# Two buffers for x instead of three, and the first x batch ahead of Wq in the load queue

**Profile.** The page is one execution under the profiler, slowest core; times in us unless marked ns, Lnnn a source line. Parts: engine busy times, 40 slices in busy tenths (PEclk is TensorE's granted clock), DMA queues, the critical chain, the costliest instruction groups (busy, mean ns, idle before and its releaser), DMA issues. The chain is left out here.

```text
span 1061.1 us, 11393 instructions; the slowest of 8 cores (1051.1 to 1061.1 us)
## 1 busy us (share of the span) xinstructions
PE 603.7 (57%) x2834; PEld 227.5 (21%) x2834; DVE 314.3 (30%) x735; ACT 262.8 (25%) x720; POOL 96.7 (9%) x101
## 2 busy tenths in 40 slices
PE   0066556713666665656566555564328678587682
PEld 0022222301222221212222112121103223232230
DVE  0011112100323223232332232323160834617405
ACT  0000011411323223333332233231003032141332
POOL 2000000100000000000000000000033306024030
PEclk9997788755666666666666666666659888897897
DMA  9975342499233333323333333223330040130101
GB/s 120 133 98 104 61 65 44 71 176 175 54 77 65 65 76 73 72 65 65 80 66 68 72 77 68 65 64 62 66 61 0 21 110 1 47 83 0 80 1 79
DMA packets 178142, 75.05 MB, mean 71 GB/s; under 512 B 165920, under 2 KB 166048, under 8 KB 178080
## 3 DMA queue, kind: packets, MB, share of 16 engines
q1 hardware_dynamic: 165248, 48.37, 23.8%
q0 software_dynamic: 12832, 25.96, 13.2%
HBM read 43.01 MB, written 8.39 MB: 48 GB/s over the span
## 5 line engine op out<-in xcount | busy, mean ns | idle before, releaser
L503 ACT ACTIVATE p<-psc,konst 128x384 bf16<-128x384 f32 x272 | 155.5, 576 | 350.4 <-PE psc L491 339.5
L571 PE MATMUL po<-pt,vt 128*64 128x128 bf16 x408 | 63.0, 288 | 182.1 <-DMA pt<-p16n 181.9
L485 PE MATMUL psc<-maskq,ident 128*128 128x384 bf16 x272 | 105.0, 422 | 35.9 <-ACT p L503 31.0
L608 PE MATMUL pwo<-w16o,ao 128*128 128x512 bf16 x272 | 102.1, 542 | 22.5 <-DVE ao L591 22.5
L868 PE MATMUL pr<-w16r,xr 128*128 128x512 bf16 x256 | 69.1, 434 | 59.2 <-DVE xk L846 32.4
L591 DVE CAST ao<-po 128x512 bf16<-128x512 f32 x34 | 23.5, 692 | 240.4 <-PE po L576 240.4
L931 PE MATMUL pr<-w16vf,kact 128*128 128x512 bf16 x256 | 69.4, 440 | 30.6 <-DVE g L945 17.3
L571 PEld LDWEIGHTS po<-pt,vt 128*64 128x64 bf16 x408 | 36.0, 141 | 217.1 <-issue 217.1
L297 PE MATMUL paP<-xfm,w16k 128*128 128x512 bf16 x40 | 17.6, 622 | 104.2 <-DMA xfm<-x16t 104.2
L530 DVE TENSOR_SCALAR p16n<-p,rall 128x384 bf16<-128x384 bf16 x272 | 65.4, 311 | 0.2 <-issue 0.2
L576 PE MATMUL po<-pt,vt 128*64 128x128 bf16 x408 | 64.5, 291 | 0.0
(11 more groups left out here) (68 smaller groups left out, 562.8 us busy)
## 6 DMA issues: line engine op xcount, KB each, us to landing
x<-xpad POOLq DMA_DIRECT2D x17, 512.0 KB, 3.8
out<-out SPq DMA_DIRECT2D x16, 512.0 KB, 2.7
x16t<-xpad POOLq DMA_DIRECT2D x5, 1024.0 KB, 38.8
pt<-p16n SPq DMA_TRANSPOSE x136, 2.8
w16q<-wq POOLq DMA_DIRECT2D x1, 2048.0 KB, 32.4
w16o<-wo POOLq DMA_DIRECT2D x1, 2048.0 KB, 18.0
w16r<-wr POOLq DMA_DIRECT2D x1, 2048.0 KB, 30.2
w16kf<-wkf POOLq DMA_DIRECT2D x1, 2048.0 KB, 42.7
```

The lines of the kernel that those rows point to most:

```text
L485: e.matmul(psc[:, HH % 3, 0:WIN], ident[:, :], maskq[:, :], start=True, stop=False)
L503: e.activation(p16[:, tau % 2, h, :], psc[:, H % 3, 0:WIN], AF.Exp, bias=konst[:, 0:1], accum_out=sall[:, h:h + 1]).then_inc(bEX.sem, 1)
L571: last = e.matmul(po[0:64, slot * 128:(slot + 1) * 128], lhs, pt16[:, slot_a, c * 128:(c + 1) * 128], start=(c == 0), stop=(c == 2), tile_ ...
L608: e.matmul(pwo[:, nh * 512:(nh + 1) * 512], ao16[:, tau % 2, kc, :], w16o[:, kc, nh * 512:(nh + 1) * 512], start=(kc == 0), stop=False)
```

**Old kernel.**

| what | value |
|---|---|
| measured time, median of 2 runs | 1059.97 us (1059.86 to 1060.09) |
| the profiled execution's own time | 1062.6 us |
| its span (slowest core, core 1) | 1061.1 us |
| spans of the eight cores | 1051.1 to 1061.1 us |
| PE, DVE, ACT, POOL busy, share of the span | 57%, 30%, 25%, 9% |
| GpSimd's issues before the first x batch: to landing | kvmask 9.1 us, w16k 14.2, w16v 19.5, w16q 32.4, bo 31.7 |
| DMA share and GB/s, 20 to 40 us | 1.07, 161 GB/s |
| DMA share and GB/s, 50 to 55 us | 1.48, 52 GB/s |
| DMA share and GB/s, 55 to 60 us | 1.17, 179 GB/s |
| DMA share and GB/s, 75 to 80 us | 0.02, 3 GB/s |
| granted TensorE clock, 60 to 80 us, 80 to 100 us | 1.00, 0.66 |

**Task.**

```python
q = (x @ Wq + bq)...; k = (x @ Wk + bk)...; v = (x @ Wv + bv)...
scores = jnp.einsum('bgrsd,bgswd->bgrsw', qg, k_win)
probs = jax.nn.softmax(scores, axis=-1)
out = jnp.einsum('bgrsw,bgswd->bgrsd', probs, v_win)
...
x = _layernorm(x + out @ Wo + bo)
# FFN
xr = mu_r * x + (1.0 - mu_r) * x_prev
xk = mu_k * x + (1.0 - mu_k) * x_prev
r = sigmoid(xr @ W_r.T); k_act = square(relu(xk @ W_k.T))
x = _layernorm(x + r * (k_act @ W_v.T))
```

**Modification.**

`x16t` goes from three buffers to two. The load of batch g + 2 is no longer issued ahead at group g; it is issued at group g + 1 and waits until the transposes of group g have read the buffer that it shares. In GpSimd's queue the first x batch is put before `w16q` and `bo`, where it stood behind them.

```diff
-        nc.sbuf_tensor("x16t", [128, 3, 4, D], BF16) as x16t,
+        nc.sbuf_tensor("x16t", [128, 2, 4, D], BF16) as x16t,
...
         v_wv = g_dma(w16v[:, :, :], wv_in.ap().rearrange("(c p) n -> p c n", p=128))
-        v_wq = g_dma(w16q[:, :, :], wq_in.ap().rearrange("(c p) n -> p c n", p=128))
-        v_bo = g_dma(bo16[:, :], bo_in.ap())
...
                 e.dma_start(
-                    x16t[:, b % 3, 0:rows // 128, :],
+                    x16t[:, b % 2, 0:rows // 128, :],
...
+        load_xbatch(0)
+        v_wq = g_dma(w16q[:, :, :], wq_in.ap().rearrange("(c p) n -> p c n", p=128))
+        v_bo = g_dma(bo16[:, :], bo_in.ap())
         for g in range(NG if astage >= 1 else 0):
...
             load_xbatch(g)
             load_xbatch(g + 1)
-            load_xbatch(g + 2)
...
-                slot = (m // 4) % 3
+                slot = (m // 4) % 2
...
-            xb_war[g + 3] = tuple(grp_tr)
+            xb_war[g + 2] = tuple(grp_tr)
```

**Outcome.** Faster: a run takes 0.62% less time than it did.

The changed kernel takes 1056.26 us (median of 33 runs, 1053.23 to 1075.33) against 1062.71 us for the kernel before, measured again beside it (32 runs). The ratio is 0.9938, 95% interval 0.9926 to 0.9950, over the runs in which neither half of the chip ran slower at a lower clock: 6.6 us less (0.0062 of 1062.71), small but clear.

What follows compares the result with a forecast made beforehand. The DMA engines were taken as the limit up to the first matmul, with the projection groups a strict chain behind it. 1060.0 us less 4.5 (5.6 gained, less about 1.1) gave 1055.5 us, range 1051 to 1061.

Steps and rivals of the forecast that it cites:

- The end moves by as much as the first matmul moves: Projection stage, five groups in strict chain: kernel end shifts as much as the first matmul, forecast 4.5 us earlier.
- The work is moved, not removed: Before the first matmul: batch 0 ahead of w16q runs four transposes earlier, but their DMA work delays w16q and batch 1.
- 5.6 us for batch 2, less about 1.1 us: Before the first matmul: batch 2's DMA time gained, less an estimate for the last two transposes running alone; 4.5 us saved.
- No new wait: Later projection groups: batch 2, issued near 59 us, lands near 68, needed at about 79; batches 3 and 4 also in time.
- The way to the other side: Before the first matmul: four transposes amid w16q's load slow all loads, batch 1 lands near 60 us, kernel 1063; no separate chance.

**Why the prediction was right, and which term was off.**

The forecast was 1055.5 us, that is 4.5 us less; measured were 1056.26 us and 6.6 us less. (Over 32 runs the kernel before read 1062.71 us, 2.7 us more than the 1059.97 from which the sum had started; from there the sum would have given 1058.2. So the gain is the number to judge, and the closeness of the time is partly luck.) The first matmul was forecast at 58.7 us, 4.5 us earlier, from one core; on the mean of the cores it came 7.2 us earlier.

**The main cause.** The transposes that the first matmul waits for hardly get on while loads from GpSimd's queue are in flight (0.11 MB of their 1.57 in the 4 us from 44 to 48 us on the slowest core after the change, 1.26 MB in the 6.9 us after that), and the first matmul comes 6.3 to 7.4 us after the last of these loads has landed. The change takes the load of batch 2 (1 MB) out of that queue and issues it beside the first group's matmuls, where the DMA engines are idle (share 0.00 to 0.01 from 65 to 75 us after the change). So the last load ahead of the first matmul lands at 45.7 instead of 52.9 us (means of eight cores), and the first matmul comes at 52.5 instead of 59.7. With this alone, and w16q left ahead of batch 0, the kernel took 1060.87 us against 1068.52, ratio 0.9936 (0.9913 to 0.9959): as much as the whole change. With the other half alone, batch 0 ahead of w16q, it took 1068.50 us, ratio 0.9995 (0.9966 to 1.0025), and the first matmul came no earlier: no effect that shows.

**"The end moves by as much as the first matmul moves": right.** The first matmul came 7.2 us earlier (52.5 against 59.7 us, means of eight cores), the attention stage 7.0 us, the kernel 6.6 us.

**"The work is moved, not removed" by the new order: right.** With batch 0 ahead of w16q the transposes started at 34.5 instead of 41.0 us and the first matmul came at 60.7 instead of 59.7 us. With the small loads moved to ScalarE as well, in the changed kernel, they started at 27.8 instead of 32.3 us and the first matmul came at 54.2 instead of 52.5.

**"5.6 us for batch 2, less about 1.1 us": the term that was mis-sized.** It measured 7.2 us with the whole change and 6.1 us (59.7 less 53.6) with batch 2 late alone, against the 4.5 forecast. The 5.6 was the distance between two landings on one core, and it was nearly right: on the mean of the cores before, batch 1 landed at 47.2 and batch 2 at 52.9 us, 5.7 us apart. Batch 1 itself then landed 1.5 and 0.9 us earlier than that (at 45.7 and 46.3), one execution each; why stays open. So the last load moved by 7.2 and 6.6 us, and nearly all of it reached the first matmul. The 1.1 us was taken off because the last two transposes would have nothing beside them to fill the engines; no row stood behind it. In the kernel before, too, the bulk of the transposes ran with nothing beside it, after the last load (1.24 of 1.57 MB in the 6.7 us from 56.4 to 63.1 us on core 1), so that this tail was the same before and after, 6.8 us on the mean.

The picture behind the term was a shared budget: loads and transposes fill the engines together, and what is removed is gained. What the runs showed is nearer to one after the other: a transpose packet took about 190 ns on the slowest core after the change (85 to 209 ns on the eight) while the last loads were in flight, and 20 ns afterwards.

The Trainium skill ("DMA: Bandwidth & Descriptors", section "Issuing engines are not separate DMA queues") says that transfers started by any of the issuing engines run on the same 16 DMA engines and interleave. The trace agrees that they share them, with the prices above. The section "Queues, rings and completion order" of that page has each DMA engine take turns between queues a packet at a time. Where loads fill all the engines, the trace bears this out: at the start of the attention in the kernel before, 396 packets of transposes went through beside 400 of loads in 5 us. By such turns a small packet (about 250 bytes for the transposes, 1.57 MB in 6336) waits for a large one (about 1,900 for the loads, 0.08 MB in 42).

Turns on one engine do not by themselves explain the last microseconds before the first matmul, for there most engines had no load left. From 44 to 48 us on the slowest core after the change, 42 packets of loads took 10.8% of the engines' time, that is as much as 1.7 engines, or 24 packets for each of these; the transposes' 453 packets are 28 for each of the sixteen. So it looks as if all engines got on with the transposes at the pace of the few that still had loads. This is an estimate from counts: the same sum, over the 4 us before the last load landed, gives 24 to 26 and 25 to 55 packets on the eight cores before, and 24 to 25 and 26 to 43 after, where 5076 packets in 6.9 us without loads would be 184 for each engine in 4 us. Why it should be so stays open, and no run tested it. Nor did any run vary the number of transposes in flight, which the kernel keeps to three (each waits on the semaphore of the one three before it).

**"No new wait": right.** That the later load of batch 2 would make no group wait came out: batch 2 was issued at 55.21 us, landed within 9.9 us and was needed at 75.31. The group took 31.05 us instead of 30.94.

**The way to the other side** was that four transposes in the midst of the w16q load delay batch 1 and bring 1063 us. They do take longer to issue (17.92 us against 15.77), but they start ten microseconds earlier, and batch 1, now the last load, landed at 48.1 us on that core (7.22 plus 40.9), not near 60. The loads held up the transposes, hardly the other way about: a load's packet took 162 ns beside the transposes and 221 ns before they began (core 1 of the kernel before, 50 to 56 and 40 to 45.2 us).

**What the runs refuted later**, an expectation of the experiments and not of the prediction: that with batch 1 also ahead of w16q (the weight of Q, 2 MB), K and V could run before w16q lands. K came at 54.4 us, not at 41 to 48, and at 55.6 us when the transposes were also freed from the small loads: the first matmul followed the landing of w16q by 6.9 and 6.4 us, though it doesn't read it.

**What to carry to other kernels.**

When transposes by DMA stand ahead of the first matmul, look for the last big load issued before them or beside them, and take out of that queue what isn't needed yet: one batch of 1 MB taken out gave a ratio of 0.9936, while a new order of the same loads gave 0.9995, and an earlier start of the transposes brought the first matmul no earlier. Here the prefetch of batch 2 cost time because it stood among the loads ahead of the first matmul; issued a group later it still had 10 us to spare, and the third buffer brought nothing that shows (0.9933 with it, 0.9938 without, on different chips).

**What the runs showed of the hardware.**

- Transposes by DMA all but stand still beside loads: 453 packets in 4 us while batch 1 was landing, 5076 in the next 6.9 us (core 0 of the changed kernel). In all eight kernels the first matmul came 6.3 to 7.4 us after the last load (means), whether the transposes had begun 5 or 20 us before it.
- Where loads fill all engines, one packet of a transpose goes through for one packet of a load: 396 beside 400 from 225 to 230 us (kernel before, core 1), where a transpose took up to 26.9 us to land, against a median of 2.8.
- A DMA share over 1 does not mean much data: those 4 us moved 48 GB/s, the 6.9 us after them 182 GB/s.
- The end of a queue of loads is slow: its last 0.15 MB took 6 us in the kernel before, with transposes beside it, at 12.8% of the engines' time, though its packets took no longer than earlier (162 ns against 221).
- Small loads that wait for one another are slow beside a full queue. Six loads of at most 4 KB, each issued when the last had landed, kept the sync engine until 34.36 us in the changed kernel; a single one took up to 11.9 us to land. Freeing the transposes from them brought the first matmul no earlier here (54.2 against 52.5 us).
